# One block for the norm, the sorted views, the first gathers and the first graph-attention layer, opened behind the dense stage

### Which function is being tuned?

```python
h = jnp.maximum(_layernorm(x, axis=-1), 0.0)
x = x + _L0_gnn_ref(h, edge_index, edge_weight1, ...)
h = jnp.maximum(_layernorm(x, axis=-1), 0.0)
x = x + _L1_gnn_ref(h, src, dst, ...)
h = jnp.maximum(_layernorm(x, axis=-1), 0.0)
x = x + _L2_gnn_ref(h, edge_index, edge_attr_16, ...)
h = jnp.maximum(_layernorm(x, axis=-1), 0.0)
x = x + _L3_gnn_ref(h, edge_index, ...)
return x

def _gat_layer(x, src, dst, edge_attr_full, W, att, b, ew, eb):   # of _L2_gnn_ref, called 5 times
    edge_emb = edge_attr_full @ ew.T + eb
    xw = x @ W
    xj = xw[src].reshape(-1, H, D) + edge_emb.reshape(-1, H, D)
    xi = xw[dst].reshape(-1, H, D)
    alpha = jnp.einsum('ehd,hd->eh', xi, att_i) + jnp.einsum('ehd,hd->eh', xj, att_j)
    alpha = jax.nn.leaky_relu(alpha, NEG_SLOPE)
    amax = jax.ops.segment_max(alpha, dst, num_segments=N)
    ea = jnp.exp(alpha - amax[dst])
    denom = jax.ops.segment_sum(ea, dst, num_segments=N)
    alpha = ea / (denom[dst] + EPS)
    aggr = jax.ops.segment_sum(xj * alpha[..., None], dst, num_segments=N)
    return aggr.mean(axis=1) + b
```

### Which lines change?

The norm, the views and the first gathers leave the block `prologue`. They stand in a new block together with the first layer, whose body is now the function `graph_layer`; layers 1 to 4 keep a block each. So the barrier, the clearing and the second barrier stand behind the dense stage and no longer between the views and layer 0. The load of the sorted records (`rec`), the first thing that SyncE does in `sorted_views`, moves with them. Inside the new block TensorE waits on a semaphore until all one-hot matrices are made before layer 0 reads them. The wait for the store of the edge counts (`spilled`) moves from VectorE and ScalarE to SyncE at the end of `prologue`. The body of a layer is otherwise moved unchanged.

```diff
-        for work in (constants, prologue, block2, norm3, block3):
+        for work in (constants, prologue, first_layer, block2, norm3, block3):
             work(g)
             g.stage.end()
...
         block1(g, block, node_norm(g, "n1", block, g.turn_rest))
+        @block.sync
+        def _(sp):
+            sp.wait_ge(g.spilled, 16)
+
+
+def first_layer(g):
+
+    with g.nc.Block(name="b2_0") as block:
         settled = node_norm(g, "n2", block)
         sorted_views(g, block, settled)
         first_gathers(g, block)
+        graph_layer(g, block, 0)
+    g.stores += g.layer_stores
...
+    g.onehots_made, g.onehots = s_ev, 2 + 2 * BATCHES
...
         dve.wait_ge(s_rec, 16)
-        dve.wait_ge(g.spilled, 16)
...
         act.sem_inc(s_ev, 2)
-        act.wait_ge(g.spilled, 16)
...
-def attention(g, block, name, H, F, weights_, bias, logit_terms, ahead=0, last_layer=False):
+def attention(g, block, name, H, F, weights_, bias, logit_terms, ahead=0, first=False, last_layer=False):
...
         pe.wait_ge(q["split"], 1)
+        if first:
+            pe.wait_ge(g.onehots_made, g.onehots)
         with pe.Fori(0, GROUPS // 2) as i:
...
-def block2(g):
+def graph_layer(g, block, l):
...
+    w_l = g.w2x[:, l, :]
+    summed = attention(g, block, f"b2_{l}", H, F, w_l, None, g.attr_part[:, :, l * H:(l + 1) * H], 0 if l else g.ahead, l == 0, l == L - 1)
...
+    g.layer_stores = len(trios) if l < L - 1 else 0
+
+
+def block2(g):
+
+    nc, L = g.nc, g.L
+    for l in range(1, L):
         with nc.Block(name=f"b2_{l}") as block:
...
+            graph_layer(g, block, l)
         g.stage.end()
-        g.stores += len(trios) if l < L - 1 else 0
+        g.stores += g.layer_stores
```

More of the change, by code:

```diff
@@ L1895, in block2 @@
     side_ready = [max(order.index(homes[t][0]) + 1 for t in range(p, e)) for n, p, e in trios]
-    for l in range(L):
-        w_l = g.w2x[:, l, :]
-        with nc.Block(name=f"b2_{l}") as block:
[L1899 to L2011, removed]
@@ new lines, in graph_layer @@
+    w_l = g.w2x[:, l, :]
+    summed = attention(g, block, f"b2_{l}", H, F, w_l, None, g.attr_part[:, :, l * H:(l + 1) * H], 0 if l else g.ahead, l == 0, l == L - 1)
+    names = ("dve", "means", "sides", "turned", "rows_copied", "side_copied", "out", "hT", "h_turned", "h")
+    q = {n: g.sem(f"b2_finish_{n}") for n in names}
+    lot = Lot(g.deep)
+    den = lot.take([P, H, T])
+    mean = lot.take([P, T, H, D])
+    side = lot.take([P, T, AT])
+    meanT = lot.take([P, 2 * len(trios), PER_BANK, P])
@@ new lines, in graph_layer, with _ @@
+    sideT = lot.take([AT, T, P])
+    @block.vector
+    def _(dve):
+        c = Chain(dve, q["dve"])
+        dve.wait_ge(summed, g.CH)
+        dve.memset(side[:, :, AT - 1:AT], 1.0)
+        for hd in range(H):
+            for ts, sums, (b, k) in message_tiles(g, hd * g.HEAD, STEP - 1, STEP):
+                last = dve.tensor_scalar(den[:, hd, ts].rearrange("p (b k) -> p b k", b=b).unsqueeze(3), sums, 1.0e-16, None, ALU.add)
+        c.step(last)
+        c.step(dve.reciprocal(den, den))
+        c.step(dve.tensor_scalar(den, den, 1.0 / H, None, ALU.mult))
+        for hd in range(H):
+            for ts, sums, (b, k) in message_tiles(g, hd * g.HEAD, D, STEP):
+                last = dve.tensor_tensor(side[:, ts, hd * NA:(hd + 1) * NA].rearrange("p (b k) w -> p b k w", b=b), sums,
+                                         den[:, hd, ts].rearrange("p (b k) -> p b k", b=b).unsqueeze(3).broadcast_to([P, b, k, NA]),
+                                         ALU.mult)
+        last.then_inc(q["sides"], 1)
+        for n, p, e in trios:
+            for hd in range(H):
+                found = bank[n + 4 * hd][:, 0:(e - p) * STEP].rearrange("p (k w) -> p k w", w=STEP)[:, :, 0:D]
+                dve.tensor_tensor(mean[:, p:e, hd, :], found, den[:, hd, p:e].unsqueeze(2).broadcast_to([P, e - p, D]),
+                                  ALU.mult).then_inc(q["means"], 1)
+        for n, p, e in trios:
+            dve.wait_ge(q["out"], n + 1)
+            dve.tensor_scalar(g.hT[:, p * P:e * P], bank[n][:, 0:(e - p) * P], g.floor2[:, l:l + 1], None,
+                              ALU.max).then_inc(q["hT"], 1)
@@ new lines, in _, with turn_means, multiply, turn_back @@
+    @block.tensor
+    def _(pe):
+        def turn_means(n):
+            p, e = trios[n][1:]
+            for hd in range(H):
+                b = n + 4 * hd
+                pe.wait_ge(q["means"], 2 * n + hd + 1)
+                for t in range(p, e):
+                    tr = pe.transpose(bank[b][:, (t - p) * P:(t - p + 1) * P], mean[:, t, hd, :], g.ident[:])
+                for t in range(T):
+                    if homes[t][0] == b:
+                        tr = pe.transpose(bank[b][0:AT, homes[t][1]:homes[t][1] + P], side[:, t, :], g.ident[:])
+                tr.then_inc(q["turned"], 1)
+        def multiply(n):
+            p, e = trios[n][1:]
+            pe.wait_ge(q["rows_copied"], n + 1)
+            pe.wait_ge(q["side_copied"], side_ready[n])
+            into = bank[n][:, 0:(e - p) * P]
+            for hd in range(H):
+                pe.matmul(into, w_l[:, hd * F:(hd + 1) * F], meanT[:, 2 * n + hd, 0:e - p, :].rearrange("p k e -> p (k e)"),
+                          start=hd == 0, stop=False)
+            pe.matmul(into, g.ew[:, l, :], sideT[:, p:e, :].rearrange("p k e -> p (k e)"),
+                      start=False, stop=True).then_inc(q["out"], 1)
+        def turn_back(n):
+            p, e = trios[n][1:]
+            pe.wait_ge(q["hT"], n + 1)
+            for t in range(p, e):
+                tr = pe.transpose(bank[n + 4][:, (t - p) * P:(t - p + 1) * P], g.hT[:, t * P:(t + 1) * P], g.ident[:])
+            tr.then_inc(q["h_turned"], 1)
+        pe.wait_ge(q["sides"], 1)
+        turn_means(0)
+        turn_means(1)
+        multiply(0)
+        turn_means(2)
+        multiply(1)
+        turn_means(3)
+        turn_back(0)
+        multiply(2)
+        turn_back(1)
+        multiply(3)
+        turn_back(2)
+        turn_back(3)
@@ new lines, in _, with copy_means, copy_rows @@
+    @block.scalar
+    def _(act):
+        def copy_means(n):
+            p, e = trios[n][1:]
+            for hd in range(H):
+                b = n + 4 * hd
+                act.wait_ge(q["turned"], 2 * n + hd + 1)
+                copied = act.copy(meanT[:, 2 * n + hd, 0:e - p, :].rearrange("p k e -> p (k e)"), bank[b][:, 0:(e - p) * P])
+                if hd == H - 1:
+                    copied.then_inc(q["rows_copied"], 1)
+                for t in range(T):
+                    if homes[t][0] == b:
+                        copied = act.copy(sideT[:, t, :], bank[b][0:AT, homes[t][1]:homes[t][1] + P])
+                copied.then_inc(q["side_copied"], 1)
+        def copy_rows(n):
+            p, e = trios[n][1:]
+            act.wait_ge(q["h_turned"], n + 1)
+            act.copy(g.h[:, p:e, :].rearrange("p k d -> p (k d)"), bank[n + 4][:, 0:(e - p) * D]).then_inc(q["h"], 1)
+        for n in range(len(trios)):
+            copy_means(n)
+        for n in range(len(trios)):
+            copy_rows(n)
@@ L2012, in block2, with _ @@
+    @block.sync
+    def _(sp):
+        for n, p, e in trios if l < L - 1 else ():
+            sp.wait_ge(q["h"], n + 1)
+            sp.dma_start(g.nodes_d[:, p:e, :], g.h[:, p:e, :]).then_inc(g.stored, 16)
+    g.layer_stores = len(trios) if l < L - 1 else 0
+def block2(g):
+    nc, L = g.nc, g.L
+    for l in range(1, L):
+        with nc.Block(name=f"b2_{l}") as block:
+            graph_layer(g, block, l)
         g.stage.end()
-        g.stores += len(trios) if l < L - 1 else 0
+        g.stores += g.layer_stores
```

### What did one profiled run look like?

The page is one execution under the profiler, slowest core; times in us unless marked ns, Lnnn a source line. Parts: engine busy times, 40 slices in busy tenths (PEclk is TensorE's granted clock), DMA queues, the critical chain, the costliest instruction groups (busy, mean ns, idle before and its releaser), DMA issues. The chain is left out here.

```text
span 2393.5 us, 40312 instructions
## 1 busy us (share of the span) xinstructions
PE 1839.0 (77%) x11437; PEld 1296.4 (54%) x11444; DVE 1483.6 (62%) x3990; ACT 442.7 (18%) x872; POOL 1286.9 (54%) x1290
## 2 busy tenths in 40 slices
PE   6556599878856787687777777687768776999998
PEld 3243355532255685575566655575557554666665
DVE  8878688488697884885468644974378444222222
ACT  0131142467752000000010001000100002222221
POOL 2777778770056675777747774777476770000000
PEclk9999999988968898898788977897879787999999
DMA  4000000030011121222211221122124220000000
GB/s 126 2 1 1 12 8 9 9 124 29 1 36 45 47 53 40 56 54 53 53 42 52 54 54 42 52 53 54 40 54 158 53 54 11 0 0 0 0 0 11
DMA packets 56387, 92.42 MB, mean 39 GB/s; under 512 B 25917, under 2 KB 40361, under 8 KB 55498
## 3 DMA queue, kind: packets, MB, share of 16 engines
q0 software_dynamic: 40768, 63.28, 10.5%
q1 hardware_dynamic: 15498, 27.55, 3.3%
HBM read 75.38 MB, written 15.29 MB: 38 GB/s over the span
## 5 line engine op out<-in xcount | busy, mean ns | idle before, releaser
L1606 POOL DMA_INDIRECT arena<-node_rows,idx x894 | 852.4, 953 | 389.9 <-issue 193.5
L1454 PE MATMUL ps<-arena,scratch 128*128 128x145 f32 x3720 | 652.4, 330 | 177.4 <-issue 84.3
L1454 PEld LDWEIGHTS ps<-arena,scratch 128*128 128x128 f32 x3720 | 563.3, 214 | 268.7 <-issue 263.0
L1558 DVE TENSOR_SCALAR scratch<-lane,rec,logits 128x128 f32<-128x128 f32 x1860 | 525.3, 362 | 275.2 <-PE ps L1454 269.7
L2103 PE MATMUL ps<-arena,h_sb 128*128 128x512 f32 (+1 forms) x720 | 256.3, 514 | 0.0
L692 POOL DMA_INDIRECT sorted_edges<-rec,idx x177 | 203.5, 1150 | 56.8 <-issue 53.3
L506 POOL DMA_INDIRECT paired_edges<-attr_part,idx x167 | 175.7, 1052 | 87.9 <-issue 50.0
L2103 PEld LDWEIGHTS ps<-arena,h_sb 128*128 128x128 f32 x720 | 136.5, 191 | 115.0 <-issue 114.9
L1411 PE MATMUL ps<-scratch,arena 128*128 128x80 bf16 x2880 | 155.6, 213 | 47.0 <-DVE scratch L1495 27.5
L1411 PEld LDWEIGHTS ps<-scratch,arena 128*128 x2880 | 139.3, 105 | 63.1 <-issue 56.7
L2189 DVE TENSOR_TENSOR arena<-ps,arena 128x512 f32<-128x512 f32 (+1 forms) x36 | 21.3, 592 | 227.5 <-PE ps L2103 227.5
(11 more groups left out here) (393 smaller groups left out, 2145.9 us busy)
## 6 DMA issues: line engine op xcount, KB each, us to landing
arena<-node_rows,idx POOLq DMA_INDIRECT x930
edge_counts<-arena SPq DMA_DIRECT2D x1, 6400.0 KB, 19.7
arena<-edge_counts SPq DMA_DIRECT2D x1, 6400.0 KB, 19.8
sorted_edges<-rec,idx POOLq DMA_INDIRECT x177
paired_edges<-attr_part,idx POOLq DMA_INDIRECT x167
node_rows<-h_sb SPq DMA_DIRECT2D x12, 192.0 KB, 2.0
sorted_edges<-rec SPq DMA_DIRECT2D x1, 2112.0 KB, 11.5
rec<-sorted_edges SPq DMA_DIRECT2D x1, 2112.0 KB, 7.8
```

What stands on the lines that cost most here:

```text
L1454: mm = pe.matmul(g.ps[:, bass.ds(at + hd * g.HEAD, STEP)], hot[:, c % HOTS, hd, :], ring[:, c % SLOTS, :], start=False, stop=True, skip_gr ...
L1558: last = dve.tensor_scalar(hot[:, k, hd, :], g.lane[:], g.rec[:, ch, R_DLO:R_DLO + 1], lg[:, ch, hd:hd + 1], ALU.is_equal, ALU.mult)
L1606: pool.indirect_dma_start(ring[:, ch % SLOTS, 0:D], None, g.table, bass.IndirectOffsetOnAxis(ap=g.idx[:, 0, ch:ch + 1], axis=0)).then_inc( ...
```

### How long did it take before?

| | before |
|---|---|
| median of 3 runs | 2391.34 us (2391.27 to 2396.25) |
| the profiled execution | 2395.3 us, span 2393.5 us |
| mean granted TensorE clock | 0.893 |
| PE busy | 1839.0 us (77%) |
| DVE busy | 1483.6 us (62%) |
| POOL busy | 1286.9 us (54%) |
| ACT busy | 442.7 us (18%) |

### What was predicted before the run?

One chain (norm, views, scores, logits and scans on VectorE with TensorE, then summing) bounds the kernel where the change acts; afterwards gathers pace the layer. -6.8 + 0.9 = -5.9 us, 2391.3 to 2385.5 us, range 2382 to 2390.

### Did it help?

New time over old: 0.9972, so close to no change.

| | before | after |
|---|---|---|
| median (range), measured beside each other | 2395.89 us (2391.27 to 2400.17) | 2388.18 us (2385.06 to 2395.18) |
| ratio after to before, 95% interval | | 0.9972 (0.9965 to 0.9980) |
| the same, on another chip | 2398.0 us | 2388.22 us, ratio 0.9964 (0.9955 to 0.9974) |
| the profiled execution | span 2393.5 us | span 2393.2 us |

The change makes the kernel 0.28% faster by the ratio, 6.7 us of 2395.9, with an interval from 4.8 to 8.4 us; the two medians lie 7.7 us apart. The spans of the two profiled executions are nearly the same, so they can't be subtracted: single executions of either kernel lie up to 10 us apart. What can be compared is one stretch at a time.

The account below looks back on a forecast made before the run.

Parts of the forecast that it names:

- The removed wait (6.8 us): In front of layer 0: VectorE's 6.81 us of idle time leave the chain, and layer 0's end moves one to one.
- The added barrier (0.9 us): Behind the dense stage, where VectorE went on after 0.24 us: the same barriers put 0.9 us on the chain.
- The record load behind the barrier: Starting near 664 us behind the new barrier, it lands near 672, wanted at 673.6: hides with about 1.5 us to spare.
- What the 6.8 us were: At the old barrier: about 5 us are GpSimd finishing outstanding gathers, 0.9 us clearing and its barrier; the 5 don't follow.
- The sum (-5.9 us): Whole kernel: -6.8 us removed plus 0.9 us added, from 2391.3 to 2385.5 us, 0.25% faster.
- the clock was left alone: TensorE's clock gets no term, as TensorE idles for several microseconds either way.
- later layers "only shift": Layers after layer 0: they only shift in time, with no gain or loss of their own.
- The way to the other side that was named: Wait belongs to closing the large stage, follows it to the dense stage; late record load adds 1 to 2 us: about 2393.

### Why was the prediction right, and where two of its steps fell short?

**The main cause.** The gain comes from the barrier that no longer stands between the first gathers and layer 0. It made VectorE wait for GpSimd's drain (each engine drains, that is finishes its work, before it signs a barrier), and nothing else on the chain was late. Before, VectorE finished the views at 734.7 us and GpSimd's drain of its outstanding gathers ended at 740.3 us; VectorE restarted at 741.5 us, 6.8 us idle. After, it isn't idle there at all. With that barrier put back into the changed kernel the idle time was 6.27 and 4.88 us in two traces, the stretch from the end of the dense stage to gather 84 was 144.11 and 144.73 us instead of 139.17 and 138.13, and the ratio to the kernel before was 0.9981 and 0.9990 instead of 0.9972 and 0.9964. With the old barrier left in place and only 30 gathers ahead of it instead of 36, the drain was over in time, the idle time fell to 1.27 us, and the kernel was 0.26% faster (interval 0.16 to 0.36%), about as much as by the change. The barriers carry 5.1 us of the gain of 6.7 us. In the traces another 2.3 us come from the last stage, which the forecast didn't have.

**The removed wait (6.8 us): right.** The forecast took VectorE's idle time in front of layer 0 as wholly on the chain, because gathers pace the layer only from the moment when summing begins. Both traces after have GpSimd still waiting at gather 84, 4.95 and 3.94 us where it was 6.45 us, so it kept slack and the earlier start arrived in full at gather 84, and at the last gather of the layer as well (266.7 and 265.6 us from the dense end, where it was 273.5 and 273.3 us).

**The added barrier (0.9 us): nearly right.** The forecast put the clearing and its barrier on the chain behind the dense stage. It cost 1.13 us: VectorE idles 1.37 us behind the dense stage where it idled 0.24 us. No gather stood in front of it, so nobody had to wait for a drain, although the stage that closes is the large one: GpSimd's drain there was over at 532.0 us, 137 us before.

**The record load behind the barrier: right.** The forecast had it hide with about 1.5 us to spare; it had 1.7 us (in by 678.6 us, used at 680.3 us).

**What the 6.8 us were: the first step that fell short.** The forecast read about 5 us of them as outstanding gathers and nothing as the closing of this block. Counted from the start of the last gather to VectorE's restart, the barrier took 7.32 us in both traces of the kernel before but 4.81 and 4.66 us where the same 36 gathers stood in front of the barrier of a small block. So 2.6 us went with the block. About 0.5 us of it are the clearing and second barrier: the first barrier opened at 740.4 us and the second at 741.4 us before, against 742.4 and 742.8 us. About 2 us are a longer drain of GpSimd, 6.1 us after the start of the last gather against 4.1 and 4.0 us. Its length goes by how many DMAs GpSimd has issued since its drain before: 380 in the large block, 344 of them scatters that were issued some 200 us or more before, and 36 in the small one (a table in the last section has all seven traces). It didn't hurt the sum, as behind the dense stage this drain had long ended.

**The sum (-5.9 us): a little small, and for the second step that fell short.** The measured gain is 6.7 us (4.8 to 8.4), and 8.6 us on the second chip (6.2 to 10.8). By the means of two traces each, the barriers gave 5.1 us (6.2 us of idle time gone, 1.1 us added). The views and the start of layer 0 were 2.0 us shorter after, and the end of layer 0 was 2.0 us longer. These stretches run in part at 1.2 and in part at 2.4 GHz, from one execution to the next in other parts, and here they cancel: from the dense end to the start of layer 1 it is 297.5 against 292.3 us, 5.2 us. The last stage gave 2.3 us more, 7.5 us in all.

The step that fell short is that the clock was left alone and later layers "only shift". Its reason, that TensorE idles for several microseconds in front of layer 0 either way, didn't hold, as that idle time went from 8.66 to 1.75 us. It did no harm at that place: the first 80 matmuls took 4.44 us both before and after. At the end of layer 0 the mean granted clock was 0.93 and 0.90 before and 0.84 and 0.75 after, which goes with the 2.0 us lost. In the last stage it was at 1.00 instead of 0.50 for the first 20 matmuls. That stage took at least 2.2 us less in each of four traces with the split block (the changed kernel, and the same with its barrier put back) than in each of three traces without it (the kernel before, and the same with 30 gathers ahead). That is a part of the gain which no line of the change explains. Its cause stayed open.

So the mechanism was right and carries 5.1 of the 5.9 us that were forecast for it; that the whole kernel gained as much as the forecast, and not less, is luck. So is the closeness of the time, 2388.2 against 2385.5 us. The forecast counted from a median of three runs, 2391.3 us, and twenty runs put the kernel before at 2395.9 us; 5.9 us below that is 2390.0 us, the edge of the range.

The way to the other side that was named, that the wait at the barrier would follow the large stage to its new place, didn't happen: 1.37 us there, not 6.8.

### What carries over to other kernels?

Most of this barrier's price was the engine that drained last at it: before moving one, look at each engine's drain in front of it and at what that engine still has to do. A barrier can be put behind a large stage at little cost (1.13 us here) if that engine drained long before. GpSimd with gathers just issued is a bad neighbour for a barrier; either let the gathers run on across the place where the barrier stood, or issue the last few of them behind it. Here six gathers fewer, with the barrier left where it was, gave nearly as much as the new block structure. But they used up GpSimd's slack: it no longer idled in front of gather 84, where it had idled 6.45 us, so moving many more of them would be expected to cost time.

### What did the runs show of the hardware that was not expected?

GpSimd's drain outlasts the bytes of its last gather. Data moved, in 40 slices of the stretch 734 to 742 us before, with the last gather issued from 734.19 us:

```profile
GB/s 0 0 41 205 82 0 0 0 0 266 62 0 0 0 0 0 0 0 0 0 0 0 0 0 0 0 0 0 0 0 0 0 0 0 0 0 0 0 0 0
```

Each slice is 0.2 us, so the last bytes moved by 736.2 us, and the drain ended at 740.3 us, 4.1 us later. In those 4.1 us the drain went on with no data of this core moving. In the changed kernel with its barrier put back in front of layer 0 (36 gathers in a block of their own with the norm and the views; stretch 738 to 743.5 us, slices of 0.14 us) it was about 2 us: last bytes by 740.2 us, drain over at 742.3 us.

```profile
GB/s 0 0 0 119 179 179 0 0 0 0 0 0 60 268 119 30 0 0 0 0 0 0 0 0 0 0 0 0 0 0 0 0 0 0 0 0 0 0 0 0
```

What the length of this drain goes by is seen over all blocks of the seven traces in which GpSimd issues DMAs:

| DMAs that GpSimd issued since its drain before | start of the last one to the end of the drain, us |
|---|---|
| 36 | 4.08, 3.95 |
| 150 | 4.60 in all four |
| 156 | 5.09 |
| 186 | 7.54 in all thirty |
| 344 (scatters) | 3.41, 3.21, 3.22, 3.21 |
| 374 (344 scatters, 30 gathers) | 5.58 |
| 380 (344 scatters, 36 gathers) | 6.08, 6.08 |

Two of these drains, of layer 0 (150 gathers, the last from 936.21 us) and of layer 1 (186, the last from 1193.63 us) of the kernel before:

```profile
L1898 POOLq DRAIN  x1: 11976/11976/11976, 928.8 to 928.8; - x1
...
L1898 POOLq DRAIN  x1: 14979/14979/14979, 1186.2 to 1186.2; - x1
```

From 150 to 186 gathers, and from 344 to 380 DMAs, each one more adds 0.08 us. Between 186 and 344 it falls back, so the price isn't proportional to the number over the whole range; why it falls back stayed open.

The moment at which TensorE's clock rises moves whole stretches. In the views, counted from VectorE's first reading of the records, the ten microseconds from 20 to 30 ran at a mean granted clock of 0.67 in the trace before and at 1.00 in the second trace after, and the views' length was 62.0 and 60.2 us. The Trainium skill (TensorE: Matmul & The Clock Gate, Part 1: The HAM clock gate) says that the throttled state is the default, that activity releases it, and that the moment varies from run to run of one kernel. The traces agree on two levels (0.50 and 1.00) and on a moment that varies between executions. In the last stage it also went with the program: 28.0 to 28.6 us after the start of the norm in all three executions with the first block whole, and 19.3 to 21.6 us in all four with it split.
